# Where TensorE reads the next tile's expert number

**Profile.** One profiled execution on the slowest core, in us unless ns is written; L12 is line 12 of the kernel. 1 busy time (PEld: TensorE's weight loads), 2 busy tenths in 40 slices (PEclk: granted clock), 3 DMA queues, 4 the chain that ended last, 5 costly groups with the idle time before them and its releaser, 6 DMA issues. The chain is left out here.

```text
span 798.1 us, 18835 instructions
## 1 busy us (share of the span) xinstructions
PE 648.3 (81%) x6780; PEld 487.5 (61%) x6780; DVE 475.6 (60%) x1126; ACT 464.2 (58%) x814; POOL 460.5 (58%) x457
## 2 busy tenths in 40 slices
PE   6044999899424988999999999999999999986653
PEld 6043777777302765767767767667667767765452
DVE  3995786866313453676667666656766775564531
ACT  2663776566231426566775785766676766665733
POOL 3428886663263778748749749729739708604022
PEclk9999999999856999999999999989999999996766
DMA  8512555236212424233223223223222313200000
GB/s 292 209 56 55 141 142 157 76 76 64 60 30 79 134 72 131 74 90 107 67 84 120 64 88 108 72 78 107 80 84 82 106 44 114 88 2 14 2 13 14
DMA packets 52809, 69.32 MB, mean 87 GB/s; under 512 B 9360, under 2 KB 30352, under 8 KB 51824
## 3 DMA queue, kind: packets, MB, share of 16 engines
q1 hardware_dynamic: 48176, 58.81, 23.9%
q0 software_dynamic: 4544, 9.32, 5.5%
HBM read 58.26 MB, written 9.83 MB: 85 GB/s over the span
## 5 line engine op out<-in xcount | busy, mean ns | idle before, releaser
L664 POOL TENSOR_TENSOR b_act<-b_su,stage 128x512 f32<-128x512 f32 x128 | 161.2, 1274 | 111.0 <-DVE b_su L1382 98.0
L1382 DVE TENSOR_TENSOR b_su<-ps,b_silu 128x512 f32<-128x512 f32 x128 | 87.5, 689 | 120.3 <-PE ps L1518 59.1
L1678 PEld LDWEIGHTS ps_out<-wdn,b_act 128*128 128x128 f32 x1088 | 141.8, 192 | 26.5 <-issue 6.5
L1678 PE MATMUL ps_out<-wdn,b_act 128*128 128x128 f32 x1088 | 145.3, 277 | 5.5 <-POOL b_act L664 5.5
L920 ACT ACTIVATE b_silu<-ps 128x512 f32<-128x512 f32 x136 | 81.2, 597 | 99.7 <-PE ps L1518 98.5
L691 POOL DMA_INDIRECT a_rows<-x_rows,slot_token x78 | 93.5, 1198 | 47.0 <-issue 17.5
L713 POOL DMA_INDIRECT stage<-y_slots,idx_u x64 | 61.1, 955 | 41.6 <-DMA y_slots<-a_y 23.4
L877 ACT ACTIVATE a_r<-ps,b1T 128x256 f32<-128x256 f32 x156 | 61.4, 476 | 21.9 <-PE ps L1518 18.7
L1516 PE MATMUL ps<-w,stage 128*128 x312 | 55.4, 219 | 6.8 <-DVE stage L1273 6.4
L744 POOL TENSOR_TENSOR w<-w 128x512 f16<-128x512 f32 x32 | 36.3, 1157 | 34.1 <-ACT w L974 34.1
L1516 PE MATMUL ps<-B_hi,wgu_u 128*128 128x512 f16 x136 | 52.9, 389 | 2.0 <-DVE b_su L1382 2.0
(11 more groups left out here) (289 smaller groups left out, 1598.5 us busy)
## 6 DMA issues: line engine op xcount, KB each, us to landing
stage<-comb_rows SPq DMA_DIRECT2D x256, 128.0 KB, 3.0
y_slots<-a_y SPq DMA_DIRECT2D x39, 128.0 KB
stage<-a_w SPq DMA_DIRECT2D x2, 1024.0 KB, 11.2
x_rows<-a_rows SPq DMA_DIRECT2D x8, 256.0 KB, 2.3
cxC_f<-ctxT SPq DMA_DIRECT2D x8, 256.0 KB, 3.9
out<-a_r SPq DMA_DIRECT2D x8, 256.0 KB, 3.1
a_rows<-x_rows,slot_token POOLq DMA_INDIRECT x78
a_r<-ctxT SPq DMA_DIRECT2D x1, 1024.0 KB, 5.7
```

The costliest lines, as they stand in the source:

```text
L664: pool.tensor_tensor(b_act[:, n % RING, :], b_su[:, q % RING, :], b_sp[:, q % RING, :], ALU.mult)\
L1382: TT(b_su[:, q % RING, :], u_bank(n), b_silu[:, n % 2, :], ALU.mult).then_inc(b_u_used, 1)
L1678: last = pe.matmul(ps_out[:, t], b_act[:, n % RING, t], wdn[:, e * P:(e + 1) * P], start=(e == 0 and j == 0), stop=(e == NP - 1), skip_gro ...
```

**Timings so far.**

| what | value |
|---|---|
| time, median of 3 runs | 796.23 us (794.71 to 798.68) |
| the profiled execution's own time | 799.93 us |
| its span in the profile | 798.1 us |
| PE busy | 648.3 us (81%) |
| DVE, ACT, POOL busy | 475.6, 464.2, 460.5 us |
| expert tiles, first to last load of an expert number | 69.4 to 203.2 us |
| PE busy, 170 to 210 us | 35.34 of 40 us, granted clock 1.00 |

**Computes.**

```python
logits = jnp.einsum('bsd,de->bse', context, Wg) + bg
scores_topk, idx_topk = jax.lax.top_k(logits, K)            # K = 2 of E = 8
weights = jax.nn.softmax(scores_topk, axis=-1)
combine = jnp.sum(jax.nn.one_hot(idx_topk, E) * weights[..., None], axis=-2)
h = jax.nn.relu(jnp.einsum('bsd,edf->bsef', x, W1) + b1)    # 128 -> 512
y = jnp.einsum('bsef,efd->bsed', h, W2) + b2                # 512 -> 128
out = jnp.einsum('bsed,bse->bsd', y, combine)
```

**Change tried.** The load of the next tile's expert number moves from the loop over tiles, where it stood between `rows_T` and `hidden`, into `hidden`: there it comes ahead of the third of the four groups, thus between the sixth and the seventh matmul, and it reads the number of the tile after the one that is being multiplied. The number of loads stays 39, and up to three numbers are held instead of two.

```diff
             def hidden(k, m, expert):
                 pe.wait_ge(a_xT_ready, k + 1)
                 for f in range(FC):
+                    if f == FC // 2 and k + 1 < NTILE:
+                        held.append(expert_of(k + 1))
                     at_least(pe, a_r_ready, (k - 2) * FC + 2 * (f // 2) + 2)
...
                 if k + 1 < NTILE:
-                    held.append(expert_of(k + 1))
                     hidden(k + 1, (k + 1) % 4, held[1])
```

**Outcome.** The kernel now needs 1.0% less time.

The changed kernel takes 788.81 us in the median of 5 runs (787.28 to 789.97) against 796.23 us before (794.44 to 799.39). That is 7.4 us or 0.9% by the medians. The ratio of the runs on record is 0.9899, with a 95% interval from 0.9878 to 0.992: about 1% faster.

The account below looks back on a forecast made before the run. PE was taken as the fullest engine in the expert tiles, its issue and DVE stops alternating in a two-tile loop. From a gain between 2.6 and 6.6 us it took 4.5 us: likeliest 791.8 us, range 788.5 to 796.0.

Parts of the forecast that it names:

- what the gap was: Before a tile's first hidden matmul: the expert-number register load holds PE's sequencer, median 465 ns; 20 issue stops, 6.6 us in all.
- At most this is worth 6.6 us: Head of the hidden matmuls: removing the issue gap brings relus, split and next output forward, gaining at most 6.6 us.
- what comes back in mid-tile: Behind six hidden matmuls: part of the gap, 0.3 us, may return, as the sequencer's lead may be no longer than before.
- a hole hurts less behind the matmuls that release the first relus: Mid-tile: two relus keep ScalarE busy 0.79 us against 0.95 us, so the chain sees about 0.16 us; 2.6 us of gain left.
- what takes over: Before the output matmuls: 17 stops of 6.4 us end with DVE's split, which comes forward once the gap goes.
- 4.5 us of gain: Whole kernel: the gain taken between 2.6 us, if the gap partly returns mid-tile, and the 6.6 us cap.
- The rival that would have made it slower: Load uncovered mid-tile in all 39 tiles, 0.3 us each: about 5 us more, 801 us; slower by over 0.5% had chance 0.07.

**Why the prediction was right in direction and too small.**

**The main cause.** The change is faster because the gap at the head of the hidden matmuls, from a tile's last output matmul to the next tile's first hidden one, fell from 22.89 to 10.11 us in sum over 37 tiles. The register load of the next tile's expert number, which made it, now stands behind six hidden matmuls, where only 3.5 us of holes come back. With 2.3 us lost again in front of and inside the output matmuls, the expert tiles are 7.0 us shorter in the profiles, and the median time fell by 7.4 us.

**Right: what the gap was.** The prediction put it down to the load that holds PE's sequencer. With the number read a tile earlier but at the old place, so that no matmul right behind the load needed it, the kernel took 796.17 us, as before; the place counts, not the distance. In Perfetto Trace Analysis, section Sequencer Loop, the Trainium skill has engine instructions pushed into a queue by the sequencer; the trace agrees, since in a tile of the changed kernel the sequencer starts the load at 187.7 us, while the sixth hidden matmul, which stands ahead of it in the program, starts only at 188.14 us. In Advanced Engine Details and Errata, section Sequencer Loop, the Trainium skill lists that other engine instructions can be read and queued while a control instruction is executed in microcode. The run with the early load at the old place does not show that for this load: no matmul from behind the load started before the load's last step, and the first came 0.28 us after the start of that step; but a wait instruction and register work for the matmul's weights' address stand between the two as well.

**Wrong: "At most this is worth 6.6 us".** This term of the sum failed: the load at the head was worth 12.8 us. The 6.6 us were the idle time noted as issue in 20 stops. Of these, only 18 with 6.0 us stand in front of hidden matmuls that the load's move could bring forward; one of 0.46 us is in front of the first tile, and one of 0.15 us is inside output matmuls. And the trace notes idle time only from the modelled end of the instruction before. The four transposes are given 0.39 us, and without a load the hidden matmuls follow them after 0.23 us. So a tile with no stop noted had lost time too. Such a tile of the kernel before, in the timeline:

```profile
196.88 0.22 PE L1518 MATMUL ps<-w,stage 128*128 x1
196.94 0.39 PE L1573 MATMUL ps_misc<-ident,a_rows 128*128 128x128 f16 x4
197.34 0.28 PE L1516 MATMUL ps<-a_xT,w 128*128 128x256 f16 x1
```

From 196.88 to 197.34 are 0.46 us, where the changed kernel takes 0.28 us in every tile but the last: 0.18 us lost with no idle time to be seen. A tile that does show a stop, of 0.29 us in front of the hidden matmul at 194.21:

```profile
193.47 0.22 PE L1518 MATMUL ps<-w,stage 128*128 x1
193.53 0.39 PE L1573 MATMUL ps_out<-ident,a_rows 128*128 128x128 f16 x4
```

From 193.47 to 194.21 are 0.74 us, 0.46 us more than the 0.28 us, and so some 0.17 us more than the stop. Summed over the 37 tiles, 6.8 of the 12.8 us stood in no issue stop there.

**Wrong size: what comes back in mid-tile.** The prediction let a gap of 0.3 us return in 20 tiles, 6.0 us of holes, as long as at the old place. It came back in nearly all tiles, but with a median of 0.10 us, 3.5 us in sum. The load itself is shorter in the new place, 301 ns in the median against 465 ns, and the next matmul starts 0.75 us after its start and not 1.04 us, in part since a wait instruction that stood behind the load is no longer there; the matmuls queued ahead cover some 0.66 us of it, as much as before.

**Not shown: that a hole hurts less behind the matmuls that release the first relus.** With the load behind the third matmul, ahead of that release, the kernel took 792.03 us, but the hole was larger as well, 0.16 us in the median and not 0.10 us. The longer hidden matmuls (4.2 us in sum) account for the longer stage (3.1 us) without the relus. No run had one without the other.

**Right in kind, left out of the sum: what takes over.** The prediction had DVE's split end the other stops, in front of the output matmuls, but took it to come forward with the gap and had no term for a longer wait there. That wait grew by 1.9 us, from 12.99 to 14.86 us. With the load behind the ninth matmul the hole is down to 0.05 us, but the wait takes up the gain, the expert tiles are as long as after the change (132.72 and 132.79 us), and the kernel took 790.22 us. With a single load for all tiles, so that all use the first tile's expert, the hidden matmuls have no hole left, the wait rises to 18.32 us, and the kernel took 789.05 us. So the change took most of what there was; the expert tiles were 2.3 us shorter in that one profile, which the times don't show.

**The outcome.** 791.8 us were forecast, with 788.5 to 796.0 as the range, and 4.5 us of gain (which would leave 791.7 us), a value chosen between 2.6 and 6.6 us and not worked out; the measured median, 788.81 us, lies at the range's lower edge. A gain of at most 6.6 us leaves 789.6 us, so by the medians the kernel was faster than the prediction's own cap allowed, and only a range that reached past the cap took it in. The mechanism and the side were right; the price of the load at the head was put at half of what it was, and the cap was taken from it. The rival that would have made it slower, a load uncovered in mid-tile in all 39 tiles at 0.3 us each, happened only where the cover is short: with the load in the middle of the output matmuls these took 0.40 us more per tile, and the kernel took 797.91 us.

**What to carry to other kernels.**

Price a stop of a pipelined engine by the start times of the instructions around it, against the same pair in a tile that has no stop, and not by the idle time noted: modelled ends hid half of the loss here. In these runs a register load cost least behind six or nine wide matmuls that were already queued; behind narrow ones, or right behind the transposes, 0.3 to 0.4 us of it per tile stayed uncovered. Once the next wait has taken over (here the split on DVE), a better place gains little or nothing: behind the ninth matmul the holes were smaller, the wait longer and the time no shorter.

**What was not expected of the hardware.**

The same load from the same table took about 300 ns in the middle of hidden or output matmuls (295 ns at the least), and 465 to 530 ns in the median right behind the four transposes, with 21 and 28 of 37 loads over 400 ns. Ahead of the transposes 11 loads were still that slow, and 10 of these 11 started close to the start of a gather on POOL. Loads of 300 ns and loads of 500 ns both occur while DVE's cast runs, so that alone is not the reason; what it is stays open.

From the start of a quick load to the next PE instruction it is 0.74 to 0.76 us inside the matmuls, more than twice the 0.30 us of the load itself: 0.15 us of register work, the check of the bounds, and some 0.2 us from there to the next matmul come behind it.
